# Attention beside a mixture of experts: a plan of its own for the first batch, query halves that overlap, and steps spread over more slots

## What was changed

The first batch gets a plan of 142 slots, the others keep 192 with their steps moved. A maximum step is halved (512 keys, two banks, 64 steps), and its results for the two key halves are joined by one more operation. The scores of the first query half begin once its maxima are placed, while the maxima of the second half go on; a score step is one pair of heads (64 steps, one a slot), on banks 4 and 5 alone, except in the first batch's second query half, where bank pair 0 alternates with it. The first four tiles of the output projection stand among the second half's scores. In the first batch all of x is loaded at once into memory that the experts use later, and ACT normalises it. Of the 48 weight pieces 28 stand beside the first attention and 20 beside the first expert layer, two slots apart. In the later batches the lags between a step and its user are longer by one or two slots.

```diff
+FIRST = 142
 SLOTS = 192
-NSLOT = (NB + 1) * SLOTS + 8
+NSLOT = FIRST + NB * SLOTS + 8
...
-M_UNIT = {30 + (i * 34) // 32: i for i in range(32)}
-MT = {47: 0, 64: 1}
-S_STEP = {66 + i: i for i in range(32)}
-V_STEP = {67 + i: i for i in range(32)}
-TAIL1 = {(120 + 5 * t if t < 4 else 150 + 4 * (t - 4)): t for t in range(TT)}
-TAIL2 = {146 + 4 * t: t for t in range(TT)}
-SUMS = 178
+BARE = plan(front=range(8), lags=(0, 0, 1, 2), qk={6: 0, 7: 1, 10: 2, 11: 3},
+            v={8: (0, 1), 9: (2, 3), 14: (4, 5), 16: (6, 7)}, maxima=12, join=(44, 76), scores=51,
+            heads=(87, 93, 99, 105, 118, 120, 122, 124), hlags=(1, 3, 5, 7),
+            hidden=(116, 117, 119, 121, 127, 129, 131, 133), glags=(1, 2, 3), sums=136, onward=141)
+BESIDE = plan(front=(0, 3, 6, 9, 17, 20, 23, 26), lags=(1, 3, 3, 4), qk={14: 0, 15: 1, 31: 2, 32: 3},
+              v={16: (0, 1), 17: (2, 3), 33: (4, 5), 34: (6, 7)}, maxima=38, join=(70, 102), scores=78,
+              heads=(114, 121, 128, 135, 150, 154, 158, 162), hlags=(2, 3, 5, 6),
+              hidden=(146, 150, 154, 158, 162, 166, 170, 174), glags=(2, 3, 5), sums=180, onward=185)
...
-    SPLIT_SLOT[30 + (_n * 26) // 10 if _n < 26 else 100 + 9 * (_n - 26) if _n < 34 else 194 + 3 * (_n - 34)] = _n
+SPLIT_SLOT = {(9 + 16 * n // 5 if n < 24 else 86 + 7 * (n - 24) if n < 28 else FIRST + 2 + 2 * (n - 28)): n
+              for n in range(NSPLIT)}
...
+    def max_bank(b, i):
+        return PAIR[0] if b or i % 2 else EXPERT[0]
+
+    def score_bank(b, i):
+        return EXPERT[0] if b == 0 and i >= PAIRS // 2 and i % 2 else S_BANK
...
         def maxima(b, i):            # PE
-            else:
-                pe.wait_ge(max_free, b * 32 + i)
-            for k in range(2):
-                for j in range(2):
-                    rows = slice(j * HR, j * HR + QKROWS)
-                    last = pe.matmul(ps[:, PAIR[j] + k, :], qa[rows, hp, qt * P:(qt + 1) * P],
-                                     kz[rows, hp, k * BANK:(k + 1) * BANK], start=True, stop=True)
+            if b and i:
+                pe.wait_ge(max_free, b * MAXIMA + i)
+            elif i >= 2:
+                pe.wait_ge(max_free, i - 1)
+            for j in range(2):
+                rows = slice(j * HR, j * HR + QKROWS)
+                last = pe.matmul(ps[:, max_bank(b, i) + j, :], qa[rows, hp, qt * P:(qt + 1) * P],
+                                 kz[rows, hp, kh * BANK:(kh + 1) * BANK], start=True, stop=True)
...
         def scores(b, i):            # PE
-            for pair in range(2):
-                if i:
-                    pe.wait_ge(exp_done, b * 64 + 2 * i + pair - 1)
+            if b or i <= PAIRS // 2:
+                if i:
+                    pe.wait_ge(exp_done, b * PAIRS + i)
+            else:
+                pe.wait_ge(exp_done, i - 1)
...
         def maxima(b, i):            # DVE
-            nc.vector.reduce_max(mrow[:, qh, col:col + 5:4],
-                                 ps[:, PAIR[0]:PAIR[0] + 4, :].rearrange("p (j a) n -> p j (a n)", j=2),
-                                 AX.X).then_inc(max_free, 1)
+            bank = max_bank(b, i)
+            nc.vector.reduce_max(mpart[:, kh, col:col + 5:4], ps[:, bank:bank + 2, :], AX.X).then_inc(max_free, 1)
+
+        def join_maxima(b, qh):
...
+            nc.vector.tensor_tensor(mrow[:, 0:32], mpart[:, 0, :], mpart[:, 1, :], ALU.max
+                                    ).then_inc(max_joined, 1)
```

More of the change, by code:

```diff
@@ L1 @@
 from contextlib import ExitStack
+from dataclasses import dataclass
 import concourse.bass as bass
@@ L51 @@
-S_STEP = {66 + i: i for i in range(32)}
-V_STEP = {67 + i: i for i in range(32)}
-O_COPY = {67 + 8 * u + 8: u for u in range(4)}
-BACK = {k + 1: u for k, u in O_COPY.items()}
-HEADS_OUT = {k + 2: u for k, u in O_COPY.items()}
-TAIL1 = {(120 + 5 * t if t < 4 else 150 + 4 * (t - 4)): t for t in range(TT)}
-TAIL2 = {146 + 4 * t: t for t in range(TT)}
-SUMS = 178
-GATE_A, GATE_B, GATE_EXP, GATE_C = 177, 179, 180, 181
+MAXIMA = 64
+PAIRS = 64
+STEPS = 32
+@dataclass
+class Plan:
+    stats: dict
+    norm: dict
+    turn: dict
+    high: dict
+    low: dict
+    qk: dict
+    qk_evac: dict
+    qk_out: dict
+    v: dict
+    maxima: dict
+    join: dict
+    scores: dict
+    values: dict
+    copy: dict
+    heads: dict
+    project: dict
+    y_evac: dict
+    y_norm: dict
+    x1: dict
+    hnorm: dict
+    hturn: dict
+    hsplit: dict
+    gate: dict
+    sums: int
+    onward: int
@@ new lines, in moved, with plan @@
+def moved(table, by):
+    return {k + by: n for k, n in table.items()}
+def plan(front, lags, qk, v, maxima, join, scores, heads, hlags, hidden, glags, sums, onward):
+    stats = {k: t for t, k in enumerate(front)}
+    evac = moved(qk, 1)
+    values = {scores + 2 * i + 2: i for i in range(STEPS)}
+    copy = {scores + 16 * u + 16: u for u in range(4)}
+    tail = {k: t for t, k in enumerate(heads)}
+    hid = {k: t for t, k in enumerate(hidden)}
+    return Plan(
+        stats=stats, norm=moved(stats, lags[0]), turn=moved(stats, lags[1]), high=moved(stats, lags[2]),
+        low=moved(stats, lags[3]), qk=qk, qk_evac=evac, qk_out={k + 1: n // 2 for k, n in evac.items() if n % 2},
+        v=v, maxima={maxima + i: i for i in range(MAXIMA)}, join={k: n for n, k in enumerate(join)},
+        scores={scores + i: i for i in range(PAIRS)}, values=values, copy=copy, heads=tail,
+        project=moved(tail, hlags[0]), y_evac=moved(tail, hlags[1]), y_norm=moved(tail, hlags[2]),
+        x1=moved(tail, hlags[3]), hnorm=hid, hturn=moved(hid, glags[0]), hsplit=moved(hid, glags[1]),
+        gate=moved(hid, glags[2]), sums=sums, onward=onward)
@@ L282, in evacuated, with oo_bank, y_buf, turn_bank @@
             eng.wait_ge(evac_done, job * HALF_JOB + n + 1)
+    def oo_bank(t):
+        return PAIR[0] if t < 4 else O_BANK
+    def y_buf(t):
+        return y_a if t < 4 or t % 2 == 0 else y_b
+    def max_bank(b, i):
+        return PAIR[0] if b or i % 2 else EXPERT[0]
+    def score_bank(b, i):
+        return EXPERT[0] if b == 0 and i >= PAIRS // 2 and i % 2 else S_BANK
+    def turn_bank(b, t):
+        return EXPERT[0] if b == 0 and t % 2 else TAIL_TP
+    def x_tile(b, t):
+        return xa[:, t % 3, :] if b else xa0[:, t, :]
+    def x_half(b, half):
+        return xt0 if b == 0 and half else xt
     block = ctx.enter_context(nc.Block())
@@ L303, in store_qk @@
             if b:
-                sp.wait_ge(qk_placed, (b - 1) * PLACES * 16 + PLACES * 16)
+                sp.wait_ge(qk_placed[half], b * PLACES * 16)
             for m in range(2):
@@ L320, in place_qk @@
                     r = j * HR + slot * E
-                    sp.dma_start(qa[r:r + E, :, cols], src[0, slot % 2, j][:, :, cols]).then_inc(qk_placed, 16)
-                    sp.dma_start(kz[r:r + E, :, cols], src[1, slot // 2, j][:, :, cols]).then_inc(qk_placed, 16)
+                    sp.dma_start(qa[r:r + E, :, cols], src[0, slot % 2, j][:, :, cols]).then_inc(qk_placed[half], 16)
+                    sp.dma_start(kz[r:r + E, :, cols], src[1, slot // 2, j][:, :, cols]).then_inc(qk_placed[half], 16)
         def store_maxima(b, qh):
@@ L438, in _ @@
         for K in range(NSLOT):
-            b, k = attention_slot(K)
+            b, k, s = attention_slot(K)
             if b is not None:
-                if k in FRONT_TP and FRONT_TP[k] + 3 < TT:
-                    load_x(b, FRONT_TP[k] + 3)
-                if b == 0 and k == 20:
+                if b and s.turn.get(k, TT) + 3 < TT:
+                    load_x(b, s.turn[k] + 3)
+                if b == 0 and k == 14:
                     sp.wait_ge(w_split, 2)
@@ L446, in _ @@
                     sp.dma_start(scr["wo"], wo16[:].rearrange("p a n -> p (a n)")).then_inc(w_saved, 16)
[L447 to L455, removed]
-                    load_wo(b)
[L457 to L462, removed]
+                if k in s.qk_out:
+                    store_qk(b, s.qk_out[k])
+                    place_qk(b, s.qk_out[k])
+                if k - 2 in s.join:
+                    store_maxima(b, s.join[k - 2])
+                if k - 3 in s.join:
+                    place_maxima(b, s.join[k - 3])
+                if s.scores.get(k) == 8:
+                    load_wo(b)
+                if s.scores.get(k) in (12, 16, 20, 24):
+                    load_residual(b, s.scores[k] // 4 - 3)
+                if k - 1 in s.x1:
+                    store_x1(b, s.x1[k - 1])
+                if s.hturn.get(k, TT) < 4:
+                    load_residual(b, s.hturn[k] + 4)
             if SPLIT_SLOT.get(K + 6, NSPLIT) < 2:
@@ L594, in _ @@
             if b is not None:
[L595 to L602, removed]
+                if k in s.stats:
+                    finish_stats("x", b, s.stats[k])
+                if k in s.x1:
+                    finish_stats("x1", b, s.x1[k])
+                if k in s.y_norm:
+                    residual(b, s.y_norm[k])
+                if k in s.y_evac:
```

(156 more changed lines are left out.)

287 lines of the change are left out of this document (127 added, 160 removed).

## What the kernel has to compute

```python
# per batch: x is (1024, 1024); 8 heads of 16 columns
h  = layernorm(x)
q, k, v = heads(h @ Wqk.T + bqk), heads(h @ Wv.T + bv)
attn = softmax(q @ k.T, axis=-1) / sqrt(128)
x1 = x + layernorm((attn @ v) @ Wo.T + bo)
h2 = layernorm(x1)
ratio = mean|h2[307:]| / (mean|h2[:307]| + 1e-8)
scores = softmax(concat(h2, ratio) @ gate_w + gate_b)
val, idx = top_k(scores, 2);  val /= val.sum(-1)
moe = 0
for i in range(2):                     # the experts of token 0 serve the whole batch
    e = idx[0, i]                      # tanh, gelu or silu for e = 0, 1, 2
    moe += val[:, i] * (act_e(h2 @ w1[e] + b1[e]) @ w2[e] + b2[e])
out = x1 + layernorm(moe)
```

## The kernel as it stood

| | us |
|---|---|
| time, median of 3 (2271.09 to 2273.87) | 2272.96 |
| the profiled execution's own time | 2273.26 |
| span of that execution in the profile | 2271.5 |
| PE busy | 1945.4 (86%) |
| DVE busy | 938.8 (41%) |
| ACT busy | 705.2 (31%) |
| POOL busy | 492.8 (22%) |

### One profiled run, no edit

One profiled execution on the slowest core, in us unless ns is written; L12 is line 12 of the kernel. 1 busy time (PEld: TensorE's weight loads), 2 busy tenths in 40 slices (PEclk: granted clock), 3 DMA queues, 4 the chain that ended last, 5 costly groups with the idle time before them and its releaser, 6 DMA issues.

```text
span 2271.5 us, 26533 instructions
## 1 busy us (share of the span) xinstructions
PE 1945.4 (86%) x10928; PEld 841.2 (37%) x10928; DVE 938.8 (41%) x1286; ACT 705.2 (31%) x861; POOL 492.8 (22%) x577
## 2 busy tenths in 40 slices
PE   4534824798899999998899999998899999999998
PEld 3200103352223445452223445542223445444443
DVE  5364124448711346438611355448511455122122
ACT  1002814121165244222164243221264243220211
POOL 2335854343000134100000234100000243000013
PEclk9655955899999999999999999999999999999999
DMA  3524733654211234530211245431112244311233
GB/s 108 171 78 160 247 119 111 241 152 183 74 57 56 112 121 166 196 112 38 75 56 56 112 139 192 151 112 57 66 48 94 83 158 158 121 74 71 96 112 130
DMA packets 93136, 264.81 MB, mean 117 GB/s; under 512 B 11088, under 2 KB 47184, under 8 KB 84304
## 3 DMA queue, kind: packets, MB, share of 16 engines
q1 hardware_dynamic: 93008, 263.06, 33.0%
HBM read 181.10 MB, written 81.92 MB: 116 GB/s over the span
## 4 chain that ended last, share of the span: by engine, by line
PE 62%; DVE 20%; POOL 7%; DMA 4%; issue 4%; ACT 2%; SPq 1%; POOLq 0%; DVEq 0%; ACTq 0%
PE ps L794 21%; PE ps L783 21%; DVE mrow L1050 11%; PE ps L694 4%; PE ps L632 4%; PE ps L658 4%; DMA wst<-in_w 2%; PE ps L680 2%; POOL xres L542 2%; PE ps L643 2%; PE ps L723 2%; PE ps L617 1%; DVE y L1079 1%; POOL wso L559 1%; DMA x1b<-scr_x 1%
## 5 line engine op out<-in xcount | busy, mean ns | idle before, releaser
L783 PE MATMUL ps<-ht,wring 128*128 128x512 f16 x3072 | 690.2, 381 | 11.2 <-DMA wring<-scr_w 11.2
L794 PE MATMUL ps<-wring,hid 128*128 128x512 f16 x3072 | 698.6, 380 | 0.0
L783 PEld LDWEIGHTS ps<-ht,wring 128*128 128x128 f16 x3072 | 296.6, 98 | 384.7 <-issue 46.4
L794 PEld LDWEIGHTS ps<-wring,hid 128*128 128x128 f16 x3072 | 289.3, 98 | 401.0 <-issue 64.8
L1050 DVE TENSOR_REDUCE mrow<-ps 128x2 f32<-128x2048 f32 x128 | 293.5, 2293 | 90.4 <-PE ps L658 87.7
L873 ACT ACTIVATE p<-ps 128x1024 f32<-128x1024 f32 x256 | 246.4, 1023 | 125.7 <-PE ps L680 125.6
L1171 DVE TENSOR_TENSOR hid<-act,hid 128x512 f16<-128x512 f32 x128 | 98.3, 768 | 365.5 <-ACT hid L915 365.2
L1190 DVE SCALAR_TENSOR_TENSOR zt<-ps,tvs,zt 128x512 f32<-128x512 f32 x128 | 95.4, 745 | 351.1 <-PE ps L794 351.1
L914 ACT ACTIVATE act<-ps,b 128x512 f32<-128x512 f32 x128 | 87.7, 686 | 459.5 <-PE ps L783 459.5
L658 PE MATMUL ps<-kz,qa 48*128 48x512 f16 x512 | 91.3, 440 | 140.9 <-DVE mrow L1050 131.3
L529 POOL TENSOR_TENSOR vare_y<-mv_y,eps 128x1 f32<-128x1 f32 x32 | 6.1, 189 | 897.6 <-DVE mv_y L1006 897.6
(11 more groups left out here) (122 smaller groups left out, 1477.2 us busy)
## 6 DMA issues: line engine op xcount, KB each, us to landing
wring<-scr_w SPq DMA_DIRECT2D x64, 1024.0 KB, 4.9
wst<-in_w SPq DMA_DIRECT2D x48, 512.0 KB, 4.9
scr_w<-wso SPq DMA_DIRECT2D x48, 512.0 KB, 3.6
xa<-in_x SPq DMA_DIRECT2D x32, 512.0 KB, 4.5
xres<-in_x SPq DMA_DIRECT2D x32, 512.0 KB, 4.5
scr_x<-xres SPq DMA_DIRECT2D x32, 512.0 KB, 2.6
scr_z<-zt SPq DMA_DIRECT2D x32, 512.0 KB, 2.9
zt<-scr_z SPq DMA_DIRECT2D x32, 512.0 KB, 4.1
```

The costliest lines, as they stand in the source:

```text
L783: last = pe.matmul(dst, wring[:, slot, c, w, f % 2 * P:(f % 2 + 1) * P], ht[a][:, c, half * BANK:(half + 1) * BANK], start=third == 0 and ...
L794: last = pe.matmul(dst, hid[a][:, c, t * P:(t + 1) * P], wring[:, 2 * dh:2 * dh + 2, c, w, :], start=c == 0 and i == 0, stop=c == DC - 1 a ...
```

## Timing with the edit

The edit saved 3.9% of the run time.

The kernel after takes 2181.77 us (median of four, 2181.27 to 2184.87) against 2272.03 us before: a ratio of 0.9605, 95% interval [0.9588, 0.9622]. That is 90 us less, where 144 us less had been forecast; 2181.77 us lies above the range of 2085 to 2172 us.

A forecast was written before the change was run, and what follows sets the result against it. The prediction took the first batch's own attention chain to set the time until the first expert matmuls. Its sum was 2273 - 110 - 45 + 16 = 2134 us; allowing somewhat more from overlap, it predicted 2128 us, range 2085 to 2172 us.

The forecast's parts named there:

- experts from about 300 us, -110 us: First batch's attention, with no expert work to hide under: experts start at about 300 us instead of 410 us, -110 us.
- Maxima from 80 us: First batch: maximum steps start at 80 us instead of 100 us.
- Scores from 133 us: First batch: scores run from 133 us to 235 us.
- Overlapped half 58 us: First batch, scores beside the remaining maxima: one bank pair, 1.8 us a step, 58 us.
- Second half 44 us: First batch: the other half of the scores, not overlapped with maxima, takes 44 us.
- Tail 65 us: First batch, from scores' end at 235 us to experts at about 300 us, with four projection tiles gone.
- 45 us back in the later batches: Later batches: of 57 us PE idle before maxima, 45 us return, as half reductions fit into expert-matmul slots.
- six more pieces beside experts, +16 us: First expert layer: six weight pieces moved beside it cost up to 33 us; half exposed, +16 us.
- PE would wait out each exp, 2330 us: Later batches, losing case: single bank pair makes PE wait 192 x 1.02 = 196 us, giving 2330 us; slower: chance 0.03.

## Review

### Why the forecast had the direction right and the size wrong

**Main cause of the gain.** The first batch's attention has no expert work beside it, and it became 84.2 us shorter: its first expert matmul comes at 325.8 us instead of 410.0 us. By the two traces, the maximum steps (scores of 128 queries, reduced by DVE to a row maximum) start 20.8 us earlier (79.7 us instead of 100.5 us), the stretch from the first of them to the first exp falls by 40.5 us (110.7 to 70.2 us), the one from the first to the last exp grows by 49.8 us (63.7 to 113.5 us), since it now holds the second half's maxima and half of the output projection, and the tail behind the last exp falls by 72.7 us (135.1 to 62.4 us). With the overlap of the query halves alone undone, the kernel took 2203.9 us instead of 2181.8 us, so the overlap gives about a quarter of the whole gain, 22 of 90 us. In the first batch the rest falls to the halved reductions on two bank pairs, the earlier start and the shorter tail; how it divides among them is read from the traces, and none of them was undone alone.

**Main cause of the shortfall.** The forecast had 2128 us, 54 us less than the 2181.8 us measured. Two things account for most of it, and it had a price for neither. One is the weight pieces in the first batch: GpSimd splits the expert weights into high and low halves in 48 pieces, and SyncE's queue loads and stores them. With GpSimd's work on a piece cut to about a third and PE kept busy by extra matmuls, the first expert matmul came 22.7 us earlier. The other is activation-table loads on ACT in the attention of the second batch, which lies beside the first batch's experts: with one function for all experts the kernel took 18.1 us less. The rest is 6 us that the forecast took off its own sum of 2134 us without a row, 5 us more in the layer with the table loads, and small misses.

**Step "experts from about 300 us, -110 us": the failing term.** It measured -84.2 us. Its parts were not equally wrong. Maxima from 80 us: 79.7 us. Scores from 133 us: 149.2 us. Overlapped half 58 us: 55.6 us. Second half 44 us: 58.6 us. Tail 65 us: 62.4 us. The two misses are 16 and 15 us. What failed is that the step took the first batch's own chain to set the time and put the weight pieces, which it had named for the kernel before, at nothing: the store of the first maxima was ready at 124.9 us and stood 15.8 us in SyncE's queue behind stores of pieces that GpSimd had not finished, and in the second half statistics of the projection stood behind pieces on GpSimd. With GpSimd's work on a piece cut to about a third and extra matmuls that kept the clock up, the scores started at 137.9 us, the second half took 48.3 us and the first expert matmul came at 303.1 us: 11 of the 16 us and 10 of the 15 us went with them. With the lighter pieces alone it came at 318.2 us in the profiled execution, whose clock was low until 180 us; with the extra matmuls alone and full pieces it came at 322.3 us, and the kernel took 2185.4 us, no less than 2181.8 us. So the pieces were what held it, and the clock mattered only once they were out of the way.

**Step "45 us back in the later batches": right where it could show, in part by luck.** The second and third stretch beside experts gained 19.1 and 14.9 us, 17 us each in the mean, against 15 us forecast for each of three. In the second, PE's idle time fell by 25 us (31 to 6 us) and its busy time rose by 6 us. Its waits before maximum steps (total, times, longest; before, then after) fell by 18.4 us:

```profile
PE ps L658 <- DVE mrow L1050: 18.6, 30, 1.7
...
PE ps L730 <- DVE mpart L1156: 0.2, 1, 0.2
```

The rise in busy time is the price of shorter steps: four small matmuls between expert matmuls took 0.53 us from start to start, two take 0.32 us, so a step cut in two costs 0.11 us more (before, then after):

```profile
576.96 0.61 PE L658 MATMUL ps<-kz,qa 48*128 48x512 f16 x4 [0.35 <-DVE mrow L1050]
577.49 2.12 PE L794 MATMUL ps<-wring,hid 128*128 128x512 f16 x9
...
506.60 0.39 PE L730 MATMUL ps<-kz,qa 48*128 48x512 f16 x2
506.92 2.12 PE L881 MATMUL ps<-wring,hid 128*128 128x512 f16 x9
```

The forecast had left that out, and was rescued by idle time of other waits, 7 us, that went too.

**What was not seen: the table loads, +24 us.** By moving scores to slots 78 to 141 the change puts 47 of a batch's 64 exps beside the second expert's first layer. Where the gate chose an expert whose function needs another table than exp, as in the first batch, ACT loads a table twice for each of 16 groups: 32 loads of 1283 ns, and a layer of 159.6 us instead of the 135.3 us of the next batch. With tanh for all three experts the loads were gone, the layer took 140.5 us and the kernel 2163.7 us, 18.1 us less. In the other two batches the same layer held no load at all. The Trainium skill, page "ScalarE: Activation LUTs", section "Table sets: the hidden batching unit", puts exp and tanh into one set and gelu into another; the trace agrees for tanh, since no load stood between exp and tanh once all experts used it. The same page of the Trainium skill, section "What ACT_TABLE_LOAD costs", gives 1283 ns for the load and about 1380 ns more for a drain. The load agrees with the trace; the drain doesn't show here: from the end of exp at 633.78 us to the start of the next function at 635.10 us are 1.32 us, the load and nothing more.

**Step "six more pieces beside experts, +16 us": near in size, and without effect on the time.** The first expert layer took 157.0 us, 25.4 us more than that of the next batch; before the change the same difference was 5.1 us, so it is 20 us more there. With GpSimd's work on all pieces cut to about a third the layer took 137 to 138 us. With 34 pieces beside the first attention and 14 beside this layer, as before the change, it took 146.5 us, so the six moved pieces alone cost 10.5 us of it (the forecast had up to 33 us and took half, without a row for the half); but the first expert matmul came 3.8 us later, and the kernel took 2180.2 us: moving the six pieces was neither loss nor gain that shows.

**Step "PE would wait out each exp, 2330 us": did not come.** This was the forecast's losing case, for the single bank pair that the scores have in the later batches. Beside experts, PE waits for the score bank only in the layer with the table loads (16.4 us); in the same layer of the next batch it waits for nothing. There the expert's eight matmuls, 1.9 us, stand between two score steps, and exp takes 1.02 us. In the first batch, where no expert work fills the gap, the single bank pair does cost: about 0.9 us of waiting in every second step.

**The balance.** -84.2 + 29.5 - 19.1 - 14.9 + 0.1 = -88.6 us between the two traces, and -90.3 us between the medians. Against the forecast's sum (-139 us, to 2134 us): +26 for the first batch, +24 for table loads, +4 for pieces beside experts, and -6 for later batches that gave 17 us and not 15 us each. That makes +48 us, 2182 us, and leaves 2 us of the difference between the traces without a name.

**What stays open.** With light pieces (GpSimd's work cut to about a third) the extra matmuls brought the first expert matmul 15 us forward in the profiled executions, but the medians differ by 4.5 us only; how much the clock takes from an average execution isn't settled. The run without the overlap had the lower clock from 93 to 233 us, so its 22 us are not the overlap's alone for certain. Whether a second bank pair for the scores would have hidden the table loads was not run. And 5 of the 24 us in the layer with table loads remained with tanh: 3.4 us of them are one wait of PE for an exp that ACT began 6.78 us late for a reason that the profile doesn't show.

### What to carry to other kernels

When a plan moves work of one engine to other slots, list what the same engine does in those slots and with which table: exp beside tanh was free of loads here, exp beside another function cost two loads of 1.28 us per group. When a stage is shortened, the background work that was spread over it can become its pace: price the queue and the engine that carry it (here 4.3 us of GpSimd per piece, and a store that waits for it in the same program as the urgent ones), and not only the chain that the profile of before shows. A step cut in two can be worth its extra cost, 0.11 us here, when the wait it removes is longer; the wait before a maximum step was 0.35 us and often more.

### What the runs showed of the hardware

A table load on ACT took 1.28 us, and the next function began 1.32 us behind the end of the one before the load. The same eight value matmuls took 1.07 us with the granted clock at 2.4 GHz and 1.93 us at 1.2 GHz. Executions of the kernel with light pieces took 2143 to 2159 us; in the slowest, the only one with a profile, the clock was at the lower level from 92 to 180 us, and what it did in the others is not shown. With three extra matmuls per maximum step, PE kept the higher clock from 55 to 141 us in a stretch in which it had dropped at 92 us without them.
